# Row normalisation of a gated feed forward moved from ScalarE to VectorE, with a new order of all engines

**Trace summary.** How to read it: one execution, slowest core, us unless ns; L and a number is a source line. 1 busy time by engine, 2 the same in 40 slices (tenths; PEclk the granted TensorE clock), 3 DMA queues, 4 the chain that set the end, 5 groups by cost and what they waited for, 6 DMA issues and landing times.

```text
span 378.9 us, 10703 instructions; the slowest of 8 cores (377.2 to 380.2 us)
## 1 busy us (share of the span) xinstructions
PE 349.2 (92%) x3818; PEld 286.1 (76%) x3819; DVE 283.8 (75%) x712; ACT 329.4 (87%) x1022; POOL 274.1 (72%) x340
## 2 busy tenths in 40 slices
PE   6688799989999999999999999999999999989865
PEld 2366677868788878889878788888788788677755
DVE  3899868968488968497999947799968578773453
ACT  4658999999999999799798889989999998999621
POOL 3899999999758895942358775699999857696200
PEclk9969999999999999999999999999999999999986
DMA  6911113101012011110003010030011012030001
GB/s 166 312 40 44 30 29 99 30 1 29 18 28 57 3 31 29 29 30 1 2 0 72 3 29 3 2 82 4 3 29 43 3 29 58 1 86 16 2 0 42
DMA packets 9188, 14.36 MB, mean 38 GB/s; under 512 B 1328, under 2 KB 4016, under 8 KB 9136
## 3 DMA queue, kind: packets, MB, share of 16 engines
q1 hardware_dynamic: 9136, 13.69, 14.5%
HBM read 5.30 MB, written 0.52 MB: 15 GB/s over the span
## 4 chain that ended last, share of the span: by engine, by line
PE 39%; ACT 31%; DVE 11%; issue 8%; POOL 7%; DMA 2%; SPq 1%; ACTq 0%; DVEq 0%; POOLq 0%
ACT P L2103 13%; PE PS L535 5%; PE PS L548 4%; PE PS L520 3%; PE PS L605 3%; ACT SQ L2060 3%; DVE SS L1271 3%; POOL P L2781 2%; PE PS L584 2%; PE PS L486 2%; PE PS L510 2%; PE PS L466 2%; ACT PT L2110 2%; ACT L2030 2%; POOL T L2749 2%
## 5 line engine op out<-in xcount | busy, mean ns | idle before, releaser
L2103 ACT ACTIVATE P<-PS,MX 128x128 f32<-128x128 f32 x256 | 94.2, 439 | 0.7 <-DVE MX L1305 0.5
L2749 POOL TENSOR_TENSOR T<-T,SIN 128x512 f32<-128x512 f32 x64 | 82.3, 1291 | 12.9 <-DVE SIN L1289 7.3
L2781 POOL TENSOR_TENSOR P<-P,RI 128x512 f32<-128x512 f32 x64 | 66.4, 1046 | 19.6 <-DVE RI L1311 19.5
L2103 ACT ACTIVATION_READ_ACCUMULATOR P<-PS,MX 128x1 f32 x256 | 69.1, 278 | 0.0
L2771 POOL TENSOR_TENSOR T<-T,RN 128x512 f32<-128x512 f32 x64 | 66.3, 1054 | 1.0
L1305 DVE TENSOR_REDUCE MX<-PS 128x4 f32<-128x512 f32 x64 | 43.0, 681 | 18.2 <-PE PS L510 18.0
L466 PE MATMUL PS<-WH,YH 128*128 128x512 f32 x96 | 44.7, 466 | 5.9 <-POOL YL L2742 3.0
L1289 DVE TENSOR_TENSOR SIN<-PS,TAB 128x512 f32<-128x512 f32 x64 | 43.2, 681 | 5.4 <-ACT SQ L2060 2.6
L2060 ACT ACTIVATE SQ<-PS 128x512 f32<-128x512 f32 x64 | 42.1, 679 | 5.6 <-PE PS L468 4.4
L1271 DVE TENSOR_REDUCE SS<-SQ 128x8 f32<-128x512 f32 x64 | 42.4, 675 | 5.8 <-ACT SQ L2060 5.7
L1279 DVE TENSOR_TENSOR T<-PS,TAB 128x512 f32<-128x512 f32 x64 | 43.0, 678 | 1.6 <-PE PS L486 0.8
(11 more groups left out here) (132 smaller groups left out, 835.4 us busy)
## 6 DMA issues: line engine op xcount, KB each, us to landing
VP<-VP SPq DMA_DIRECT2D x60, 128.0 KB, 2.3
ROWS<-in_L_ffn_wqkv_dram SPq DMA_DIRECT2D x3, 256.0 KB, 6.7
ROWS<-in_table_dram SPq DMA_DIRECT2D x2, 384.0 KB, 9.5
ROWS<-in_L_ffn_wqkv_dram SPq DMA_DIRECT2D x1, 768.0 KB, 11.2
ROWS<-in_w_dram SPq DMA_DIRECT2D x1, 682.0 KB, 11.9
X<-in_L_attn_x_dram SPq DMA_DIRECT2D x4, 128.0 KB, 7.3
WO<-in_wo_dram SPq DMA_DIRECT2D x1, 512.0 KB, 10.6
out_dram<-X SPq DMA_DIRECT2D x4, 128.0 KB, 1.8
```

Of the source, the lines that this page charges most:

```text
L2103: ins = act.activation(P[:, g, p, :], PS[:, b, 128 * p:128 * p + 128], ACT.Exp, bias=MX[:, g, p:p + 1], accum_out=SM[:, g, p:p + 1])
L2749: pool.tensor_tensor(T1[:, k, :], T1[:, k, :], SIN[:, x, :], ALU.add).then_inc(added[x], 1)
L2781: pool.tensor_tensor(P[:, g], P[:, g], RI[:, g, :].unsqueeze(2).broadcast_to([128, NPAIR, 128]), ALU.mult).then_inc(p_scaled, 1)
```

**Starting point.**

| what | value |
|---|---|
| time, median of 3 runs | 382.3 us (381.51 to 382.39) |
| profiled execution, its own time | 382.67 us |
| span of its cores | 377.2 to 380.2 us |
| PE busy | 349.2 us (92%) |
| ACT busy | 329.4 us (87%) |
| DVE busy | 283.8 us (75%) |
| POOL busy | 274.1 us (72%) |
| share of the chain that ended last | PE 39%, ACT 31%, DVE 11%, issue 8%, POOL 7% |

**Task.**

```python
def _layer(x, wqkv, qs, ksc, wo, lg, lb, w1, b1, w2, b2):
    h = shift_token(x)
    q, k, v = jnp.split(h @ wqkv, 3, axis=-1)            # 8 heads of 64
    q, k = rotary_xpos(l2norm(q) * qs, l2norm(k) * ksc)
    x = x + local_attention(q, k, v) @ wo                # window 64
    h = shift_token(x)
    mu = h.mean(-1, keepdims=True)
    var = h.var(-1, keepdims=True)
    h = (h - mu) / jnp.sqrt(var + 1e-05) * lg + lb
    h = h @ w1 + b1
    a, g = jnp.split(h, 2, axis=-1)
    h = a * jax.nn.gelu(g, approximate=False)
    return x + h @ w2 + b2

# reference; ffn is two such layers
x = x + 0.5 * ffn(_layernorm(x))
x = x + attn(_layernorm(x))     # one causal head of 128 over 1024 rows
x = x + 0.5 * ffn(_layernorm(x))
```

**Modification.**

`norm_rows` goes from ScalarE to VectorE: it subtracts the mean and multiplies by the root in one instruction for each of the two tiles of a group. The negated mean (`RNM`) on VectorE and the product of root and negated mean on GpSimd (`RSB`, second half) fall away, and the root lies in a buffer of its own (`RRS`). The mean and the root must now stay until the rows are made, which is the new wait of `rows_aggregate`. The order of the calls on every engine and the table of the PSUM banks are laid anew; the calls themselves are the same in number. Of the new order the end of VectorE's list and a part of ScalarE's are shown.

```diff
@@ -1338,7 +1337,8 @@
                 dve.bn_stats(RST[:, i, :], PS[:, b, 128 * i:128 * i + 128]).then_inc(row_stat, 1)
 
         def rows_aggregate(u):
-            on.wait_ge(row_var, 2 * u)
+            on.wait_ge(row_var, u)
+            on.wait_ge(rows_normed, u)
             for i in range(GT):
                 on.wait_ge(row_stat, GT * u + i + 1)
                 dve.bn_aggr(RMV[:, i, 0:2], RST[:, i, :]).then_inc(row_mean, 1)
@@ -1346,9 +1346,20 @@
         def rows_eps(u):
             on.wait_ge(dve_set, 1)
             on.wait_ge(row_mean, GT * (u + 1))
-            on.wait_ge(row_biased, u)
+            on.wait_ge(rstd, u)
             dve.tensor_reduce(RVE[:], RMV[:, :, 1:3], AX.X, ALU.add).then_inc(row_var, 1)
-            dve.tensor_reduce(RNM[:], RMV[:, :, 0:1], AX.X, ALU.add, negate=True).then_inc(row_var, 1)
+
+        def norm_rows(u):
+            b = BANK["YR", u]
+            on.wait_ge(down_mm, u)
+            on.wait_ge(y_turned, closed(u - 1) if u else 0)
+            on.wait_ge(back_turned, u)
+            on.wait_ge(row_mean, GT * (u + 1))
+            on.wait_ge(rstd, u + 1)
+            for i in range(GT):
+                ins = dve.tensor_scalar(NORMED[:, 128 * i:128 * i + 128], PS[:, b, 128 * i:128 * i + 128], RMV[:, i, 0:1],
+                                        RRS[:, i:i + 1], ALU.subtract, ALU.mult)
+            ins.then_inc(rows_normed, 1)
 
         def rest_of_hn(u):
...
         rows_aggregate(15)
+        x_next(13)
         rows_eps(15)
         y_next(14)
+        norm_rows(15)
         rest_of_hn(15)
-        x_next(13)
         gate(15, 0)
         gate(15, 1)
         gate(15, 2)
@@ -2115,19 +2142,6 @@
             act.copy(OT[:, :, 128 * i:128 * i + 128],
                      PS[:, BANK[f"O{i}", t], :].rearrange("p (n k) -> p n k", n=NPAIR)).then_inc(o_copied, 1)
 
-        def norm_rows(u):
-            b = BANK["YR", u]
-            on.wait_ge(down_mm, u)
-            on.wait_ge(y_turned, closed(u - 1) if u else 0)
-            on.wait_ge(back_turned, u)
-            on.wait_ge(rows_turned, u + 1)
-            on.wait_ge(rstd, u + 1)
-            on.wait_ge(row_biased, u + 1)
-            for i in range(GT):
-                ins = act.activation(NORMED[:, 128 * i:128 * i + 128], PS[:, b, 128 * i:128 * i + 128], ACT.Identity,
-                                     bias=RSB[:, 1, i:i + 1], scale=RSB[:, 0, i:i + 1])
-            ins.then_inc(rows_normed, 1)
-
         def split_hn(u):
             on.wait_ge(small_in, 16)
             on.wait_ge(up_mm, 3 * u)
...
+        guess_roots(5)
         copy_p(4, 1)
-        guess_roots(5)
+        copy_v(5, 0)
         split_y(6)
-        norm_rows(3)
+        copy_v(5, 1)
         copy_p(4, 2)
         copy_o(4, 0)
         split_hn(3)
-        copy_v(5, 1)
         copy_p(4, 3)
         square(6, 0, K)
         square(6, 0, Q)
...
         def row_rstd(u):
             on.wait_ge(dve_set, 1)
-            on.wait_ge(row_var, 2 * (u + 1))
+            on.wait_ge(row_var, u + 1)
             on.wait_ge(rows_normed, u)
-            pool.tensor_tensor(RSB[:, 0, :], RVE[:], NHALF[:, 0:GT], ALU.pow).then_inc(rstd, 1)
-            on.wait_ge(rstd, u + 1)
-            pool.tensor_tensor(RSB[:, 1, :], RSB[:, 0, :], RNM[:], ALU.mult).then_inc(row_biased, 1)
+            pool.tensor_tensor(RRS[:], RVE[:], NHALF[:, 0:GT], ALU.pow).then_inc(rstd, 1)
```

More of the change, by code:

```diff
@@ L727, in _ @@
         project(2, 0, Q)
+        project(1, 0, V)
         project(2, 0, K)
-        project(1, 0, V)
-        a_turn_w()
+        turn(1, 0, K)
         turn(1, 0, Q)
         turn_p(0, 0)
-        a_merge()
-        turn(1, 0, K)
+        a_turn_w()
         scores(1, 0)
         turn_p(0, 1)
+        a_merge()
+        project(1, 1, V)
+        values(0, 0)
+        turn_ln(3)
+        project(2, 1, K)
+        turn_p(0, 2)
         turn(1, 1, K)
-        values(0, 0)
-        project(2, 1, K)
-        project(1, 1, V)
         turn(1, 1, Q)
-        turn_p(0, 2)
         project(2, 1, Q)
         turn_p(0, 3)
-        turn_ln(3)
         scores(1, 1)
+        values(0, 1)
+        wo(0)
+        turn_p(1, 0)
         project(2, 0, V)
-        values(0, 1)
+        turn_p(1, 1)
+        turn_rows(0)
         project(2, 1, V)
-        turn_p(1, 0)
-        wo(0)
-        turn_p(1, 1)
+        values(1, 0)
         project(3, 0, K)
+        turn_p(1, 2)
         project(3, 0, Q)
-        turn_rows(0)
-        turn_p(1, 2)
+        turn_p(1, 3)
         project(3, 1, K)
-        turn_p(1, 3)
+        project(3, 1, Q)
         keep_warm("O1", 1, 1)
-        values(1, 0)
         values(1, 1)
-        turn(2, 0, Q)
-        project(3, 1, Q)
         turn(2, 0, K)
         turn_back(0)
+        wo(1)
+        turn(2, 0, Q)
+        to_gate(0, 0)
         turn(2, 1, Q)
-        wo(1)
-        to_gate(0, 0)
+        project(3, 0, V)
+        to_up(0, 0)
+        turn(2, 1, K)
         to_gate(0, 1)
-        turn(2, 1, K)
-        project(3, 0, V)
         to_gate(0, 2)
         scores(2, 0)
-        to_up(0, 0)
+        scores(2, 1)
         to_up(0, 1)
         to_up(0, 2)
-        scores(2, 1)
+        down(0)
+        turn(3, 0, Q)
+        turn_p(2, 0)
         turn(3, 0, K)
         turn_rows(1)
-        down(0)
-        turn_p(2, 0)
-        turn(3, 0, Q)
+        turn_p(2, 1)
         scores(3, 0)
-        turn_p(2, 1)
         project(4, 0, Q)
         project(4, 0, K)
-        project(4, 1, Q)
         project(4, 1, K)
         turn_p(2, 2)
-        turn_p(2, 3)
         values(2, 0)
         turn_back(1)
+        turn_p(2, 3)
+        project(4, 1, Q)
         turn(3, 1, K)
@@ L803, in _ @@
         to_up(1, 1)
+        to_up(1, 2)
+        turn_rows(2)
         turn_p(3, 0)
-        to_up(1, 2)
+        turn_p(3, 1)
+        turn(4, 0, Q)
         turn(4, 0, K)
-        turn_rows(2)
-        turn(4, 0, Q)
-        turn_p(3, 1)
         down(1)
+        values(3, 0)
         scores(4, 0)
-        values(3, 0)
-        project(4, 0, V)
-        turn(4, 1, Q)
         turn_back(2)
         turn(4, 1, K)
+        turn(4, 1, Q)
+        project(4, 0, V)
+        project(5, 0, K)
         turn_p(3, 2)
-        project(5, 0, K)
+        scores(4, 1)
         turn_p(3, 3)
-        scores(4, 1)
+        project(5, 0, Q)
         values(3, 1)
+        project(5, 1, K)
+        wo(3)
         turn_p(4, 0)
-        project(5, 0, Q)
-        project(5, 1, K)
-        project(4, 1, V)
-        wo(3)
-        project(5, 0, V)
         to_gate(2, 0)
@@ L833, in _ @@
         to_up(2, 1)
+        to_up(2, 2)
         project(5, 1, Q)
-        to_up(2, 2)
         down(2)
+        project(5, 0, V)
         turn_p(4, 1)
         turn_p(4, 2)
+        project(5, 1, V)
+        turn_back(3)
+        values(4, 0)
         turn_p(4, 3)
-        values(4, 0)
-        turn_back(3)
-        project(5, 1, V)
         project(6, 0, K)
@@ L845, in _ @@
         to_gate(3, 0)
+        project(6, 1, K)
+        values(4, 1)
+        turn(5, 0, Q)
+        turn(5, 0, K)
         project(6, 1, Q)
-        turn(5, 0, Q)
-        values(4, 1)
-        turn(5, 0, K)
-        project(6, 1, K)
+        to_up(3, 0)
         turn(5, 1, K)
         to_gate(3, 1)
+        turn(5, 1, Q)
         to_gate(3, 2)
-        turn(5, 1, Q)
-        to_up(3, 0)
         scores(5, 0)
+        to_up(3, 1)
+        to_up(3, 2)
         scores(5, 1)
-        to_up(3, 1)
         wo(4)
-        to_up(3, 2)
         down(3)
@@ L955, in _ @@
         project(8, 0, Q)
+        project(8, 1, K)
         to_gate(7, 0)
+        a_turn(2)
         project(8, 1, Q)
-        a_turn(2)
-        project(8, 1, K)
-        to_up(7, 0)
         to_gate(7, 1)
         to_gate(7, 2)
+        to_up(7, 0)
+        to_up(7, 1)
+        to_up(7, 2)
+        turn_ln(9)
+        a_project(2, Q)
         project(8, 0, V)
-        to_up(7, 1)
-        turn_ln(9)
-        to_up(7, 2)
-        a_project(2, Q)
         project(8, 1, V)
@@ L972, in _ @@
         project(9, 0, Q)
-        a_project(2, V)
+        turn(8, 0, K)
         turn_y(7)
-        project(9, 0, V)
-        turn(8, 0, K)
-        a_turn_p(4, 0)
         turn(8, 0, Q)
         project(9, 0, K)
-        a_turn_p(4, 1)
+        project(9, 0, V)
         scores(8, 0)
         turn(8, 1, Q)
+        a_turn_p(4, 0)
+        project(9, 1, K)
         turn(8, 1, K)
+        a_turn_p(4, 1)
         a_turn_p(5, 0)
-        project(9, 1, K)
+        a_project(2, V)
+        scores(8, 1)
         a_turn_p(5, 1)
-        scores(8, 1)
+        a_turn(3)
         a_values(4)
@@ L1038, in _ @@
         to_up(8, 1)
+        project(11, 0, Q)
+        to_up(8, 2)
+        turn(10, 0, K)
+        turn(10, 0, Q)
+        down(8)
         project(11, 0, K)
-        to_up(8, 2)
-        project(11, 0, Q)
-        down(8)
-        turn(10, 0, Q)
         project(11, 1, Q)
-        turn(10, 0, K)
         turn_back(9)
@@ L1073, in _ @@
         turn_p(10, 3)
+        scores(11, 1)
         values(10, 0)
```

(558 more changed lines are left out.)

650 lines of the change are left out of this document (299 added, 351 removed), and 110 rows, old and new, of the table USERS.

**After the run.** Change in run time: +1.1%.

The change takes 386.03 us in the median (385.92 to 387.20, 4 runs) against 382.35 us before: ratio 1.0109, 95% interval 1.0085 to 1.0133. It is slower by 1.1%, on the other side of what was forecast.

The account below looks back on a forecast made before the run. ScalarE and TensorE were taken to share the limit. A gain of 2.8 us less 0.5 us lost (0.3 in the middle stretch, 0.2 at the end) made 2.3 us, giving 380.0 us, likeliest 376.5 to 384.0.

Parts of the forecast that it names:

- the sum that counted only what the instructions cost: Whole kernel: 2.8 us gained less 0.5 us lost, 2.3 us faster, giving 380.0 us.
- The gain of the moved rows: In three full stretches: 4.3 us less for ScalarE, TensorE's slack 3.5 us as ceiling, about 2.8 us counted as gain.
- the three stretches in which ScalarE is full: 120 of 380 us, holding about five groups; ScalarE busy 39.13, 39.40 and 39.46 of 40 us, TensorE 38.10, 39.32 and 39.06.
- The passes' 13.7 us: Two normalising passes for each of 16 groups, 32 in all, taken off ScalarE: 13.7 us, or 0.86 us a group.
- slack of 3.5 us: TensorE's idle time in the three full stretches, 1.9, 0.7 and 0.9 us; ceiling of the gain, four fifths counted.
- 0.3 us was counted: Middle stretch, VectorE busy 38.20 of 40 us: about two groups bring 2.1 us against 1.8 us idle, 0.3 us lost.
- One reading of the stretches: VectorE has about 9 us of room in two of three full stretches, but is busy 38.20 of 40 us in the middle one.
- The cost of a pass: The 32 passes added on VectorE: 520 ns each by the nearest row of that size, at most 16.6 us in all.
- The rival named: VectorE waits at each of 16 groups for GpSimd's root, 0.2 us each, giving 385.5 us; slower by over 0.3%: 0.21.
- a new order that wins nothing: Condition inside the slower case of 385.5 us: the waits for the root come on top of it; no size of its own.
- The end of the kernel: Last rows wait until TensorE has turned the former result, not for the product, so nothing is won there.
- the 0.2 us put down as lost there: At the end, an output update now stands ahead of the last epsilon sum: 0.2 us lost.

**Why the prediction was wrong.**

**The main cause: the new order of all engines.** The same instructions, rows on VectorE and one GpSimd product less in each group, took 381.1 us in the order of before and 386.0 us in the new order. The order costs 4.9 us; the moved rows save 0.7 us (ratio 0.998, 0.9966 to 0.9993). The new order with the rows put back on ScalarE took 391.6 us, so the loss does not come from the rows. With the order of the calls goes its table of the PSUM banks, in which 427 of 491 entries stand in another bank; every run of the new order has both, so what each of the two costs is not told apart.

**The step that failed** is the sum that counted only what the instructions cost: 2.8 us gained, 0.5 us lost, and nothing, without a reason, for an order that was laid anew for about 1,900 calls on four engines. That term measured 4.9 us. Where the order's cost arises, call by call between two kernels of the same instructions, worked out from their traces as the median by which a call ends later in the new order:

```
us in the kernel with the old order    20    30    50    90   180   240   300   370
new order, later by                  +0.5  +2.4  +3.2  +4.4  +4.6  +4.8  +5.7  +5.7
```

Two executions of the same calls differ by 0.3 to 0.4 us in such a median. Over half is there by 50 us, ahead of the first rows, and most of it by 90 us; nothing is made up later. One place of it was undone: VectorE's tables for the second layer stood ahead of the sums of squares of the second chunk, and ScalarE waited 2.0 us for another product, so that GpSimd was idle for 2.57 us instead of 0.71 us at 32 us. The two table passes took 2.14 us there, each ending just behind a GpSimd pass, and 0.54 us in the kernel before. With these two calls put elsewhere the idle time was 0.98 us and the kernel took 385.2 us, 0.8 us less, which is not clear of the noise. The old order of the first 57 us, set into the whole change, gave 384.8 us, 1.2 us less, although the joint of the two orders ate 1.7 of the 2.8 us by which it led at 50 us. VectorE's clamps of the norms, held up behind GpSimd, are not the cause: with the clamps made as a sum over one element, the two orders took 379.5 and 384.9 us and stood 5.4 us apart. Which calls make the rest of the 4.9 us stays open; that none of it is made up is seen in the table.

**The gain of the moved rows was right in sign and too large in size.** It was put at 2.8 us less 0.5 us, 2.3 us, by the three stretches in which ScalarE is full; it measured 0.7 us, in the old order. Two terms were too large. The passes' 13.7 us were taken as 13.7 us less for ScalarE, but its busy time fell by 8.9 us, from 329.4 to 320.5 us: a pass overlapped what followed it (on core 1 one ended at 62.47 us, and the next instruction had begun at 62.36 us). In the three full stretches, core 1, ScalarE fell from 39.13, 39.40 and 39.46 us to 37.89, 38.82 and 38.79 us, by 2.5 us and not by 4.3 us. And TensorE's busy time there rose by 0.05, 0.15 and 0.02 us: of its slack of 3.5 us, of which four fifths were counted as gain, nearly all stayed idle, while the share of the chain went from ScalarE (31 to 22%) to TensorE (39 to 45%). That TensorE's slack was the ceiling was said; taking four fifths of it was the error. Call by call the kernel with the moved rows ended 0.9 us earlier by 90 us and 1.2 us earlier by 180 us, of which 0.3 us stood there at 50 us, before any row had moved. By 240 us it was 0.4 us, so the stretch from 180 us gave back about 0.8 us where 0.3 us was counted.

**One reading of the stretches was wrong.** The prediction put the stretch from 180 us, in which VectorE is busy 38.20 of 40 us, among the three in which ScalarE is full. ScalarE is busy 34.24 us there, and in the three full stretches VectorE had 8 to 9 us of room.

**The cost of a pass was bounded, and below the bound.** 520 ns was taken from the nearest VectorE row; it measured 403 ns, 11.6 us for the 32.

**The rival named came near in time and not in cause.** It said that VectorE would stand waiting for GpSimd's root at 0.2 us for each of 16 groups, 385.5 us. VectorE waits for the root in 5 groups, 2.8 us in all; with the moved rows in the old order it waits as long, 2.9 us in 3 groups, and that kernel is not slower. Only its aside, a new order that wins nothing, pointed to the cause, and the order did worse than that.

**The end of the kernel was read rightly:** the last rows wait 0.53 us for TensorE's turn of the former result and not for the root, which came 0.73 us before they start, so a shorter chain from variance to root is worth nothing there. For the same reason the 0.2 us put down as lost there, for an output update ahead of that chain, is not seen.

**What to carry to other kernels.**

When a change brings a small saving and a new order of everything, price the order by itself: move the instructions inside the old order first, and compare the two kernels call by call. Here a lag that arose in the first tens of microseconds, where the engines wait for each other in a chain, was carried to the end of a kernel that is full behind it; look there first for work that is not needed yet, such as tables of a later layer, ahead of sums that a chain waits for. Small VectorE passes that read and write SBUF may cost what GpSimd is doing at the time, not their own size (0.18 to 1.57 us for the same clamp).
